# The constants and shift products of a feed-forward stage are prepared inside the last two attention pairs

## The chip, the cores and the metric

The kernel runs on one core of one Trainium2 chip. The metric is device time in microseconds from the first to the last instruction of the core, as a median of runs. Engines are named TensorE (PE in the profile), VectorE (DVE), ScalarE (ACT), GpSimd (POOL) and SyncE (SP), whose queue here issues nearly all DMAs.

## The reference

A pre-norm transformer block in fp32 on x of 8 x 1024 x 256:

```python
xn = layernorm(layernorm(x)) * gamma
q, k, v = heads(xn @ Wq), heads(xn @ Wk), heads(xn @ Wv)      # 16 heads of 64
q, k = rotary(q) * 64 ** -0.5, rotary(k)
kt = k @ W_bilinear[head]
x = x + merge(softmax(q @ kt.T) @ v) @ Wo
h = layernorm(layernorm(x)) * g1 + b1n
h = gelu(h @ ternary(w1).T + b1)
h = layernorm(h) * g2 + b2n
out = x + h @ ternary(w2).T + b2
```

`ternary(w)` is `clip(round(w * s), -1, 1) / s` with `s = 1 / mean(|w|)`. The shifts b1n and b2n pass through the ternary weights, so each becomes one row: `b1n @ ternary(w1).T` is added to b1, and `b2n @ ternary(w2).T` to b2. The scale `1 / s` (alpha) is folded into the gains and into these rows.

## The kernel before

There are three blocks: a prologue, the attention and the feed-forward stage. A block ends when all engines have ended it.

The attention walks over T = 64 pairs (8 batches of 8 pairs of heads). `span(k, t, b)` is one pair; the engines run their own copies of it and meet in semaphores. Spans 2 to 49 are a hardware loop, and the others are written out, the last two (k = 62 and 63, called pair 62 and pair 63 below) among them. A span has four quarters `q`. In each, TensorE interleaves the scores of this pair (four key tiles, two heads, parts 0 to 3 at `score`) with `max_score`, the scores of the next pair from which VectorE takes row maxima (`reduce_max`, L711), so that the maxima are known before the exponentials; the three banks X[0], X[1] and M take turns for those. Then come the projections of the pair after next (none in pairs 62 and 63), and at the end of the quarter the products of the probabilities with v (L971, "PV" below). ScalarE takes the exponentials (L538) and seeds the score banks with the negated maxima (`seed`, L509). GpSimd adds up the probabilities over key tiles (L459), seven additions for each half. Pair 63 has no next pair, so no maxima.

The sums of a pair are made by TensorE from these added tiles in the next span's quarter 0 (`sums`, L841), copied by ScalarE, turned into columns by a DMA (`sum_columns`, L344), inverted by VectorE (`invert`, L600, in quarter 2), and stored and loaded back as rows (`store_inverse`, `load_inverse`). VectorE multiplies z with them two spans later (`norm_z`, L607), and SyncE stores z (`store_z`, L337). For the last pair, half 1's additions are VectorE's (`add_last`, n = 9 to 15), TensorE sums each half into all rows (`sums_last`, L852), and VectorE takes the reciprocal and the product (`norm_last`, L613, L624).

The feed-forward weights are prepared beside this: SyncE loads wo, w1 and w2 in pair 62 (`ffn_in`, L375) and z's first two tiles (L377), VectorE takes the row sums of |w1| and |w2| (`row_sums`, L670) at the end of pair 62; in pair 63 come the mean (L931 on TensorE), the three scale steps, `ternary(0)` and `ternary(1)` (L653 to L655, three steps each over 128x2048), ScalarE's copy of wo's high part (L562) and VectorE's low part (L683). SyncE's instructions stand in the order of its `span`: swaps, `store_z`, the loads of pair 62, `sum_columns`, `max_rows`, `max_seeds`, `store_inverse`, `load_inverse`.

The feed-forward block first loads six constants (L1069), widens the two shifts to 128 equal columns per tile (L1159), scales the gains (L1161), multiplies the wide shifts with W1 and W2 (L1251, L1255) and folds the products into the bias rows (L1167, L1170). Then 64 tiles of 128 rows go through a software pipeline with the steps LOAD, SPLIT (z into a high and a low part, ScalarE L1119 and VectorE L1208), Y_MADE (z @ Wo, L1265, 24 products), UP, GATE, DOWN and RES.

## Time and profile before

| | |
|---|---|
| median of 3 runs | 3535.55 us (3535.48 to 3536.8) |
| the profiled execution | 3532.18 us, its span 3530.2 us |
| TensorE busy | 3433.8 us, 97% |
| VectorE, ScalarE, GpSimd busy | 2690.6, 2309.4, 2619.9 us |
| mean granted TensorE clock | 0.991 of full speed |
| HBM read and written | 219.55 MB and 62.12 MB |

The busy times are of the whole span, in which attention takes the first 2974 us or so and the feed-forward stage the rest. A granted clock of 1.0 is 2.4 GHz, 0.5 is 1.2 GHz. In the timelines, a row is a run of equal instructions: start, how long they took together, engine, line, operation, tiles, count, and in brackets the idle time before it with what ended it. fp32 matrix products show as two passes each.

### The profile page before, as it was taken

Reading aid. Unit: us, or ns where it says so; the run is one execution under the profiler, and the core shown is the slowest. Engines: PE = TensorE matmul, PEld = TensorE weight load, DVE = VectorE, ACT = ScalarE, POOL = GpSimd, SP = SyncE. Lnnn points to the kernel's source line nnn. Section 1 sums busy time; section 2 is a strip of 40 time slices with the busy share of each in tenths; the row PEclk is TensorE's granted clock in tenths of the full one; section 3 lists DMA queues with packets and bytes.
Section 4 is the critical chain, followed back from the end, with each engine's and each line's share of the span. In section 5 each row is a group of like instructions: output and inputs, shape, how many; then the busy total and the mean of one; then the engine's idle time right before and its main releaser. Section 6 shows DMA issues by size and latency. Waiting matters only on the chain. (4 is left out here: it accounts for less than half of the span.)

```text
span 3530.2 us, 71270 instructions
## 1 busy us (share of the span) xinstructions
PE 3433.8 (97%) x21150; PEld 2213.1 (63%) x21150; DVE 2690.6 (76%) x4441; ACT 2309.4 (65%) x4402; POOL 2619.9 (74%) x1279
## 2 busy tenths in 40 slices
PE   6999999999999999999999999999999996999999
PEld 4655555555555555555555555566666663888888
DVE  6677777777777767777777777777777776899998
ACT  2666666767666767766666666667666674555555
POOL 2888888888888888888888888888888893222222
PEclk8999999999999999999999999999999998999999
DMA  5223332233333232332233333233322232333332
GB/s 199 81 93 117 100 98 91 93 113 100 99 98 117 100 101 94 115 100 99 94 116 100 100 100 112 100 100 100 118 91 90 71 111 71 92 97 98 98 97 68
DMA packets 255232, 355.81 MB, mean 101 GB/s; under 512 B 40236, under 2 KB 163628, under 8 KB 250412
## 3 DMA queue, kind: packets, MB, share of 16 engines
q1 hardware_dynamic: 245676, 343.35, 29.5%
q10 hardware_dynamic: 9216, 8.39, 0.7%
q8 instruction: 156, 2.56, 0.3%
q14 instruction: 184, 1.51, 0.1%
HBM read 219.55 MB, written 62.12 MB: 80 GB/s over the span
## 5 line engine op out<-in xcount | busy, mean ns | idle before, releaser
L459 POOL TENSOR_TENSOR prob_sum<-prob_sum,prob 128x1024 f32<-128x1024 f32 x762 | 1874.6, 2460 | 292.9 <-ACT prob L538 242.9
L538 ACT ACTIVATE prob<-scores 128x512 f32<-128x512 f32 x2048 | 1072.9, 600 | 377.7 <-PE scores L783 365.8
L711 DVE TENSOR_REDUCE row_max<-max_scores 128x1 f32<-128x512 f32 x1536 | 987.2, 683 | 429.9 <-PE max_scores L829 413.7
L971 PE MATMUL attn_out<-prob,v 128*64 128x512 f32 x4096 | 935.3, 598 | 0.0
L774 PE MATMUL scores<-q_hi,k_hi 64*128 64x512 f32 x2048 | 776.8, 416 | 10.4 <-ACT scores L509 6.6
L783 PE MATMUL scores<-q_lo,k_hi 64*128 64x512 f32 x2048 | 750.2, 395 | 0.0
L779 PE MATMUL scores<-q_hi,k_lo 64*128 64x512 f32 x2048 | 747.5, 394 | 1.8 <-issue 1.8
L971 PEld LDWEIGHTS attn_out<-prob,v 128*64 128x64 f32 x4096 | 271.3, 136 | 548.4 <-issue 546.7
L829 PE MATMUL max_scores<-k_hi,q_hi 64*128 64x512 f32 x1536 | 575.7, 427 | 6.5 <-DVE rows L701 2.7
L509 ACT ACTIVATE scores<-neg_max_seeds 128x512 f32<-128x512 f32 x1024 | 553.4, 603 | 11.6 <-DMA neg_max_seeds<-neg_max_halves 11.6
L774 PEld LDWEIGHTS scores<-q_hi,k_hi 64*128 64x128 f32 x2048 | 376.6, 185 | 282.6 <-issue 158.7
L790 PE MATMUL scores<-neg_max,ones_rows 64*128 64x512 f32 x1024 | 399.3, 392 | 0.0
L783 PEld LDWEIGHTS scores<-q_lo,k_hi 64*128 64x128 f32 x2048 | 374.4, 185 | 25.4
L459 POOL TENSOR_TENSOR prob_sum<-prob 128x1024 f32<-128x1024 f32 x127 | 304.7, 2399 | 102.7 <-ACT prob L538 102.7
L779 PEld LDWEIGHTS scores<-q_hi,k_lo 64*128 64x128 f32 x2048 | 358.2, 185 | 17.5
L1104 POOL TENSOR_TENSOR up_scale<-veps_b,halfpow 128x1 f32<-128x1 f32 x64 | 35.1, 549 | 426.7 <-DVE up_biased L1233 402.5
L711 DVE TENSOR_REDUCE row_max<-shared 128x1 f32<-128x512 f32 x512 | 347.6, 679 | 0.0
L465 POOL TENSOR_TENSOR rows<-rows 128x1024 f32<-128x1024 f32 x128 | 304.6, 2380 | 27.9 <-DMA rows<-rows 27.9
L829 PEld LDWEIGHTS max_scores<-k_hi,q_hi 64*128 64x128 f32 x1536 | 264.8, 185 | 51.6 <-DVE row_max L711 20.4
L901 PE MATMUL shared<-xt_batch,w_group 128*128 128x512 f32 x768 | 217.1, 419 | 10.7 <-issue 7.7
L829 PE MATMUL shared<-k_hi,q_hi 64*128 64x512 f32 x512 | 201.6, 394 | 0.3
L790 PEld LDWEIGHTS scores<-neg_max,ones_rows 64*128 64x128 f32 x1024 | 188.9, 184 | 16.5
(146 smaller groups left out, 4881.4 us busy)
## 6 DMA issues: line engine op xcount, KB each, us to landing
rows<-rows SPq DMA_DIRECT2D x512, 128.0 KB, 2.0
neg_max_seeds<-neg_max_halves SPq DMA_DIRECT2D x128, 512.0 KB, 4.0
w_group<-w_parts SPq DMA_DIRECT2D x30, 1536.0 KB, 6.9
attn_normalised<-z_stage SPq DMA_DIRECT2D x128, 256.0 KB, 2.1
v<-attn_normalised SPq DMA_DIRECT2D x64, 512.0 KB, 4.1
sum_inverted_rows<-sums_inverted SPq DMA_DIRECT2D x126, 256.0 KB, 4.9
x_turned_parts<-x_tile_parts SPq DMA_DIRECT2D x49, 256.0 KB, 3.0
xt_batch<-x_turned_parts SPq DMA_DIRECT2D x7, 1792.0 KB, 10.6
```

Of the source, the lines that this page charges most:

```text
L459: nc.gpsimd.tensor_tensor(sums_of(k, half), a, prob[:, n % RING, :, :], ALU.add).then_inc(added, 1)
L465: nc.gpsimd.tensor_tensor(rot[x][:, :], rot[x][:, :], swapped[x][:, :], ALU.add).then_inc(rot_made[x], 1)
L509: nc.scalar.activation(S[e][i][:, :], seeds[:, h, e, :], ACT.Copy).then_inc(seeded[e], 1)
L538: nc.scalar.activation(prob[:, n % RING, e, :], S[e][n % 2][:, :], ACT.Exp).then_inc(exped[e], 1)
L711: nc.vector.reduce_max(mx[1 - u][:, e, n // 2, n % 2:n % 2 + 1], bank_of(e, jj)[:, :], axis=AX.X)\
L774: nc.tensor.matmul(out, KH[u][rows(e), keys], QH[u][rows(e), q], start=n % 4 >= SEEDED, stop=False, skip_group_check=True)
L779: nc.tensor.matmul(out, KL[u][rows(e), keys], QH[u][rows(e), q], start=False, stop=False, skip_group_check=True)
L783: last = nc.tensor.matmul(out, KH[u][rows(e), keys], QL[u][rows(e), q], start=False, stop=n % 4 < SEEDED, skip_group_check=True)
L790: nc.tensor.matmul(out, onesr[rows(e), :], NM[rows(e), q], start=False, stop=True, skip_group_check=True).then_inc(s_made[e], 1)
L829: nc.tensor.matmul(bank_of(e, jj)[:, :], QH[v][rows(e), tile * P:(tile + 1) * P], KH[v][rows(e), cols(part)], start=True, stop=True).then_ ...
L901: last = nc.tensor.matmul(out, w[:, wp, kt, base:base + P], XT[:, xp, kt, cols(c)], start=m == 0, stop=m == len(order) - 1)
L971: nc.tensor.matmul(O[rows(e), :], V[k // 2 % 2][:, j, col:col + DH], prob[:, n % RING, e, :], start=j == 0, stop=j == 7).then_inc(pv_made[ ...
```

## The change

- SyncE loads the six constants (the two shifts, the two gains, both bias rows) in pair 62, after z's tiles and ahead of `sum_columns`; before, one was loaded in pair 63 and five in the next block. The identity is no longer loaded again.
- VectorE's `row_sums` moves from quarter 3 of pair 62 to its quarter 2, behind `invert`; the mean, the scale steps and `ternary(0)` move to the end of pair 62. `ternary(1)` is in quarter 0 of pair 63, `invert(T - 2)`, wo's low part and the gains in quarter 1, the folds in quarters 2 and 3.
- ScalarE's copy of wo's high part moves to pair 62, quarter 3, ahead of the max row. In quarter 0 of pair 63 it widens the shifts (ten activations of 128x128).
- TensorE makes the shift products in quarters 1 and 2 of pair 63, each ahead of PV.
- The last pair's half 1: VectorE adds n = 9 to 14, and tile 15 goes to `sums_last(1)` as a second operand. The sums are made in X[1] and M.
- SyncE no longer waits for the stores of z at the end of the attention block, but at the start of the next one, ahead of its loads.

The diff, cut:

```diff
                     for dst, src in ffn_in:
                         sp.dma_start(dst, src).then_inc(raw_in, 16)
-                    for dst, src in next_loads[1:]:
+                    for dst, src in next_loads:
                         sp.dma_start(dst, src).then_inc(next_in, 16)
-                if k == T - 1:
                     wait(sp, lo_made[Q], T)
                     at_rest()
-                    for dst, src in next_loads[:1]:
-                        sp.dma_start(dst, src).then_inc(next_in, 16)
+                    for dst, src in late_loads:
+                        sp.dma_start(dst, src).then_inc(late_const, 16)
...
                     store_z(t, t, h)
-            for h in two:
-                wait(sp, z_stored[h], 16 * T)
...
-                    if k == T - 1 and q == 0:
+                    if k == T - 2 and q == 3:
                         act.wait_ge(raw_in, 48)
                         nc.scalar.activation(wo_parts[0], wo_raw, ACT.Copy).then_inc(wo_made, 1)
+                    if k == T - 1 and q == 0:
+                        act.wait_ge(late_const, 16 * len(late_loads))
+                        wait(act, l_made, 4 * (T - 1))
+                        for shift, wide, tiles in ((shift1, wide1, KT), (shift2, wide2, HID // P)):
+                            for i in range(tiles):
+                                nc.scalar.activation(wide[:, i, :], ones_full[:, :], ACT.Copy, scale=shift[:, i:i + 1]).then_inc(widened, 1)
...
+            def weight_scales():
+                dve.wait_ge(ffn_total, 1)
+                link(nc.vector.tensor_scalar(wmean[:, :], X[0][:, 0:2], 1.0 / (DIM * HID), EPS, ALU.mult, ALU.max), 1)
+                link(nc.vector.reciprocal(wscale[:, :], wmean[:, :]), 2)
+                link(nc.vector.reciprocal(alpha[:, :], wscale[:, :]), 3)
+
+            def out_weights():
+                dve.wait_ge(wo_made, 1)
+                nc.vector.tensor_tensor(wo_parts[1], wo_raw, wo_parts[0], ALU.subtract).then_inc(tern_made, 1)
+
+            def scale_gains():
+                dve.wait_ge(late_const, 16 * len(late_loads))
+                for i, gain in enumerate((gain1, gain2)):
+                    nc.vector.tensor_scalar(gain[:, :], gain[:, :], alpha[:, i:i + 1], None, ALU.mult).then_inc(gained, 1)
+
+            def fold_first():
+                for h in two:
+                    dve.wait_ge(shift_made, h + 1)
+                    part = bias1r[:, h * HALF:(h + 1) * HALF]
+                    nc.vector.scalar_tensor_tensor(part, X[h][:, :], alpha[:, 0:1], part, ALU.mult, ALU.add).then_inc(folded, 1)
+
+            def fold_second():
+                dve.wait_ge(shift_made, 3)
+                nc.vector.scalar_tensor_tensor(bias2r[:, :], M[:, 0:DIM], alpha[:, 1:2], bias2r[:, :], ALU.mult, ALU.add)\
+                    .then_inc(folded, 1)
+
             def last_weights(q):
                 if q == 0:
-                    dve.wait_ge(ffn_total, 1)
-                    link(nc.vector.tensor_scalar(wmean[:, :], X[0][:, 0:2], 1.0 / (DIM * HID), EPS, ALU.mult, ALU.max), 1)
-                    link(nc.vector.reciprocal(wscale[:, :], wmean[:, :]), 2)
-                    link(nc.vector.reciprocal(alpha[:, :], wscale[:, :]), 3)
-                    ternary(0)
+                    ternary(1)
                 if q == 1:
-                    ternary(1)
-                    dve.wait_ge(wo_made, 1)
-                    nc.vector.tensor_tensor(wo_parts[1], wo_raw, wo_parts[0], ALU.subtract).then_inc(tern_made, 1)
-                    dve.wait_ge(tern_made, 3)
+                    invert(T - 2)
+                    out_weights()
+                    scale_gains()
+                if q == 2:
+                    fold_first()
+                if q == 3:
+                    fold_second()
...
-                    if q == 2 and k >= 1:
+                    if q == 2 and 1 <= k < T - 1:
                         invert(t - 1)
+                    if k == T - 2 and q == 2:
+                        row_sums()
                     if k == T - 2 and q == 3:
-                        row_sums()
+                        weight_scales()
+                        ternary(0)
                     if k == T - 1:
                         last_weights(q)
                         for n in range(4 * q, 4 * q + 4):
-                            if n > 8:
+                            if 8 < n < 15:
...
+            dve.wait_ge(tern_made, 3)
+            dve.wait_ge(gained, 2)
+            dve.wait_ge(folded, 3)
...
             def sums_last(h):
+                out = (X[1], M)[h]
                 if h:
-                    pe.wait_ge(added_last, 7)
-                    pe.wait_ge(ffn_scaled, 3)
+                    pe.wait_ge(added_last, 6)
+                    pe.wait_ge(folded, 3)
                 else:
-                    wait(pe, l_copied, T - 1)
                     wait(pe, added, 14 * (T - 1) + 7)
+                    pe.wait_ge(folded, 2)
                 for e in two:
-                    nc.tensor.matmul((M, X[0])[h][rows(e), :], ones[:, :], sums_of(T - 1, h)[:, e, :], start=True, stop=True)\
+                    if h:
+                        nc.tensor.matmul(out[rows(e), :], ones[:, :], prob[:, 15 % RING, e, :], start=True, stop=False, skip_group_check=True)
+                for e in two:
+                    nc.tensor.matmul(out[rows(e), :], ones[:, :], sums_of(T - 1, h)[:, e, :], start=not h, stop=True, skip_group_check=True)\
                         .then_inc(l_made, 1)
+
+            def shift_first():
+                pe.wait_ge(tern_made, 1)
+                pe.wait_ge(widened, KT)
+                pe.wait_ge(ffn_scaled, 1)
+                wait(pe, l_copied, T - 1)
+                wait(pe, nm_hi, 2 * T)
+                for h in two:
+                    for i in range(KT):
+                        last = nc.tensor.matmul(X[h][:, :], wide1[:, i, :], W1[:, i, h * HALF:(h + 1) * HALF].bitcast(F),
+                                                start=i == 0, stop=i == KT - 1)
+                    last.then_inc(shift_made, 1)
+
+            def shift_second():
+                pe.wait_ge(tern_made, 2)
+                pe.wait_ge(widened, KT + HID // P)
+                for i in range(HID // P):
+                    last = nc.tensor.matmul(M[:, 0:DIM], wide2[:, i, :], W2[:, i, :].bitcast(F), start=i == 0, stop=i == HID // P - 1)
+                last.then_inc(shift_made, 1)
...
-                    if k == T - 1 and q == 0:
-                        pe.wait_ge(ffn_sum, 2)
-                        nc.tensor.matmul(X[0][:, 0:2], ones_full[:, :], rowabs[:, :], start=True, stop=True).then_inc(ffn_total, 1)
+                    if k == T - 1 and q == 1:
+                        shift_first()
+                    if k == T - 1 and q == 2:
+                        shift_second()
...
+                    if k == T - 2 and q == 3:
+                        pe.wait_ge(ffn_sum, 2)
+                        wait(pe, x_red[1], 16 * T)
+                        wait(pe, x_red[0], 16 * T)
+                        nc.tensor.matmul(X[0][:, 0:2], ones_full[:, :], rowabs[:, :], start=True, stop=True).then_inc(ffn_total, 1)
...
-            for dst, src in ((shift1[:, :], b1), (shift2[:, :], b2),
-                             (gain1[:, :], g1.partition_broadcast(P)), (ident[:, :], ident_in),
-                             (gain2[:, :], g2.partition_broadcast(P)), (bias2r[:, :], bias2.partition_broadcast(P))):
-                sp.dma_start(dst, src).then_inc(const, 16)
+            for h in two:
+                sp.wait_ge(z_stored[h], 16 * T + CREDIT)
...
-            nc.vector.memset(ones[:, :], 1.0).then_inc(widened, 1)
-            dve.wait_ge(widened, 1)
-            dve.wait_ge(const, CONSTS)
-            for shift, wide, tiles in ((shift1, wide1, KT), (shift2, wide2, HT)):
-                for k in range(tiles):
-                    nc.vector.tensor_scalar(wide[:, k, :], ones[:, :], shift[:, k:k + 1], None, ALU.mult).then_inc(widened, 1)
-            for k, gain in enumerate((gain1, gain2)):
-                nc.vector.tensor_scalar(gain[:, :], gain[:, :], alpha[:, k:k + 1], None, ALU.mult).then_inc(widened, 1)
-            dve.wait_ge(widened, 1 + KT + HT + 2)
-
-            def fold():
-                for h in two:
-                    dve.wait_ge(shift_made, h + 1)
-                    nc.vector.scalar_tensor_tensor(bias1r[:, h * 512:(h + 1) * 512], H[h][:, :], alpha[:, 0:1],
-                                                   bias1r[:, h * 512:(h + 1) * 512], ALU.mult, ALU.add).then_inc(folded, 1)
-                dve.wait_ge(shift_made, 3)
-                nc.vector.scalar_tensor_tensor(bias2r[:, :], D[:, 0:DIM], alpha[:, 1:2], bias2r[:, :], ALU.mult, ALU.add)\
-                    .then_inc(folded, 1)
-                dve.wait_ge(folded, 3)
-
             def step(j, q):
-                if q == Y_MADE:
-                    fold()
...
-            pe.wait_ge(const, CONSTS)
-            pe.wait_ge(widened, 1 + KT + HT)
-            for h in two:
-                for k in range(KT):
-                    last = nc.tensor.matmul(H[h][:, :], wide1[:, k, :], W1[:, k, h * 512:(h + 1) * 512].bitcast(F),
-                                            start=k == 0, stop=k == KT - 1)
-                last.then_inc(shift_made, 1)
-            for k in range(HT):
-                last = nc.tensor.matmul(D[:, 0:DIM], wide2[:, k, :], W2[:, k, :].bitcast(F), start=k == 0, stop=k == HT - 1)
-            last.then_inc(shift_made, 1)
-
...
+        ffn_consts = gain1, gain2, bias1, bias2r, shift1, shift2, W1, W2
+        late_loads = [(shift1[:, :], a["ln1_b"]), (shift2[:, :], a["ln2_b"]), (gain1[:, :], a["ln1_g"].partition_broadcast(P)),
+                      (gain2[:, :], a["ln2_g"].partition_broadcast(P)), (bias2r[:, :], a["bias2"].partition_broadcast(P)),
+                      (bias1, a["bias1"].partition_broadcast(P))]
+        next_loads = []
```

## Rows read from the trace of the kernel before

**Rows 1.** Timeline, TensorE, pairs 62 and 63 and the stage's start.

```profile
2921.77 0.33 PE L834 MATMUL max_scores<-ident,neg_max_cols 128*128 128x128 f32 x1 [1.29 <-DVE neg_max_cols L690]
2922.03 3.65 PE L971 MATMUL attn_out<-prob,v 128*64 128x512 f32 x16
...
2955.58 3.60 PE L971 MATMUL attn_out<-prob,v 128*64 128x512 f32 x16
2964.65 1.97 PE L852 MATMUL max_scores<-prob_sum,ones 128*64 128x512 f32 x4 [5.46 <-DVE prob_sum L665]
2986.77 6.12 PE L1251 MATMUL up_bank<-w_group,ln_shift_wide 128*128 128x512 f32 x8 [20.15 <-DVE ln_shift_wide L1159]
```

**Rows 2.** Timeline, VectorE, the same stretch.

```profile
2913.30 0.25 DVE L600 RECIPROCAL sum_inverted<-sum_cols 128x16 f32<-128x16 f32 x1
2916.46 1.29 DVE L711 TENSOR_REDUCE row_max<-max_scores 128x1 f32<-128x512 f32 x2 [2.90 <-PE max_scores L829]
...
2921.63 4.47 DVE L670 TENSOR_REDUCE ffn_row_rowabs<-rows 128x1 f32<-128x2048 f32 x2
2932.02 4.98 DVE L607 TENSOR_TENSOR z_stage<-z_stage,sum_inverted_rows 128x512 f32<-128x512 f32 x2 [5.92 <-DMA sum_inverted_rows<-sums_inverted]
...
2946.97 3.39 DVE L653 TENSOR_SCALAR rows<-rows,ffn_row_scale 128x2048 f32<-128x2048 f32 x1
2950.39 1.23 DVE L654 TENSOR_SCALAR rows<-rows 128x2048 f32<-128x2048 f32 x1
...
2952.79 2.28 DVE L683 TENSOR_TENSOR xt_batch<-rows,xt_batch 128x2048 fp32r<-128x2048 f32 x1
...
2956.57 8.02 DVE L665 TENSOR_TENSOR prob_sum<-prob_sum,prob 128x1024 f32<-128x1024 f32 x6
...
2969.70 3.35 DVE L613 RECIPROCAL neg_max_seeds<-max_scores 128x512 f32<-128x512 f32 x1
2973.09 0.69 DVE L624 TENSOR_TENSOR z_stage<-attn_out,neg_max_seeds 128x512 f32<-128x512 f32 x1
...
2986.54 1.01 DVE L1161 TENSOR_SCALAR ln_gain_rows<-ln_gain_rows,ffn_alpha 128x256 f32<-128x256 f32 x2
2987.58 1.23 DVE L1208 TENSOR_TENSOR zn_lo<-v,zn_hi 128x1024 fp32r<-128x1024 f32 x1
2990.56 0.75 DVE L1167 SCALAR_TENSOR_TENSOR rows<-up_bank,ffn_alpha,rows 128x512 f32<-128x512 f32 x1 [1.75 <-PE up_bank L1251]
```

**Rows 3.** Windows: stretch, length, busy time of each engine, PEclk, DMA share, GB/s.

```profile
2968.00:2990.00 22.00, 3.23 (x4) 1.51 (x5) 10.08 (x18) 2.00 (x2) 0.10 (x1) 0.50 0.26 69
```

**Rows 4.** Waits of SyncE's queue, 2890 to 3000 us: total, times, longest.

```profile
SPq L433 <- DMA attn_normalised<-z_stage: 1.6, 1, 1.6
```

**Rows 5.** Chain that ended last, the first y: start, us.

```profile
2996.34 2.89 PE y_bank L1265 x24
```

**Rows 6.** Timeline, ScalarE, the two pairs and the stage's start.

```profile
2922.13 0.27 ACT L515 ACTIVATE neg_max_rows<-max_scores 8x128 fp32r<-8x128 f32 x1 [0.97 <-PE max_scores L834]
2922.31 2.13 ACT L509 ACTIVATE scores<-neg_max_seeds 128x512 f32<-128x512 f32 x4
...
2933.02 1.95 ACT L562 ACTIVATE xt_batch<-rows 128x2048 fp32r<-128x2048 f32 x1
...
2977.40 2.00 ACT L1119 ACTIVATE zn_hi<-v 128x1024 fp32r<-128x1024 f32 x2 [21.97 <-ACTq L1112]
```

**Rows 7.** DMA issues, 2890 to 3000 us: count, KB each, median us to landing.

```profile
x_in<-in_x SPq DMA_DIRECT2D x3, 128.0 KB, 4.0
```

**Rows 8.** Timeline, SyncE's issues in pair 62.

```profile
2900.27 7.44 SPq L377 DMA_DIRECT2D v<-attn_normalised  x2
2907.89 1.58 SPq L344 DMA_DIRECT2D sum_cols<-sum_rows  x1
...
2914.38 0.36 SPq L332 DMA_DIRECT2D neg_max_seeds<-neg_max_halves  x1
```

**Rows 9.** Windows with the DMA rate (last column), pair 62 and the constants' load.

```profile
2911.00:2912.00 1.00, 1.00 (x12) 0.96 (x9) 1.00 (x2) 0.93 (x2) 1.00 (x2) 1.00 1.20 289
...
2983.00:2984.00 1.00, 0.00 (x0) 0.00 (x0) 0.00 (x0) 0.00 (x0) 0.00 (x0) 0.50 0.94 145
```

More of the change, by code:

```diff
@@ L177, in adds_by, with attention @@
     return 7 * (n // 8) + max(n % 8, 1)
-def attention(nc, x, xt_scr, w_scr, z_scr, inv_scr, nm_scr, w_out, late, late_in, stage, XT, W, V, WB, prob, space, ident, gam, alpha, ffn_in, ffn_parts, next_loads):
+def attention(nc, x, xt_scr, w_scr, z_scr, inv_scr, nm_scr, w_out, late, late_in, stage, XT, W, V, WB, prob, space, ident, gam, alpha, ffn_in, ffn_parts, next_loads, late_loads, ffn_consts, z_stored):
     with ExitStack() as ctx:
@@ L232, in attention @@
             "last_sums_inverted"))
[L233 to L234 removed]
+        next_in, raw_in, late_const = sem("next_in2"), sem("ffn_raw_in"), sem("ffn_consts_in")
+        widened, shift_made, folded, gained = (sem(f"ffn_{n}") for n in ("shifts_widened", "shifts_made", "shifts_folded", "gains_scaled"))
         x_in, x_stored = sem("x_in2"), [sem(f"x_stored2{u}") for u in two]
@@ L612, in norm_last @@
                 wait(dve, l_made, 4 * (T - 1) + 2 * h + 2)
-                nc.vector.reciprocal(seeds[:, 0, h, :], (M, X[0])[h][:, :]).then_inc(last_inv, 1)
+                nc.vector.reciprocal(seeds[:, 0, h, :], (X[1], M)[h][:, :]).then_inc(last_inv, 1)
                 dve.wait_ge(last_inv, h + 1)
@@ L1325, in build @@
         alpha = sb("ffn_alpha", [P, 2], F)
+        gain1, gain2, bias2r = sb("ln1_gain_rows", [P, DIM], F), sb("ln2_gain_rows", [P, HID], F), sb("bias2_rows", [P, DIM], F)
+        shift1, shift2 = sb("ln1_shift_cols", [P, KT], F), sb("ln2_shift_cols", [P, HID // P], F)
         w_out = ctx.enter_context(nc.semaphore("w_out"))
+        z_stored = [ctx.enter_context(nc.semaphore(f"z_stored{h}")) for h in range(2)]
         FW = DIM * HID // P
```

29 lines of the change are left out of this document (8 added, 21 removed).

## The prediction

> **What bounds the kernel now.** I read the page first, for the shape of the whole. TensorE is busy 97% of 3530.2 us and its granted clock is full in nearly all slices; besides the first slice only the 34th of 40 falls out (2912 to 3001 us, 0.8), and it holds most of the last two attention pairs and the step into the feed-forward stage. The diff touches nothing before pair 62, so everything is decided there. The profiled execution took 3532.18 us, 3.4 under the median 3535.55; the sum below is a difference, and I put it on the median.
>
> Then the timelines of that stretch, engine by engine. TensorE's last products with v (PV, here) of pair 62 begin at 2922.03, those of pair 63 at 2955.58, ending about 2959.2 [rows 1]. VectorE is behind by then: it waited 5.92 us for the inverse rows at 2932.02, ran without a break from there, did the sum additions of 1.3 us, six of them in 8.02 up to 2964.6, and ended its last product at 2973.8 [rows 2]. So the end of attention is VectorE's. TensorE idles, and its clock is at 0.50 from 2968 to 2990 [rows 3]. After it comes the gap in which no tile work is done: SyncE waits 1.6 us for the store of z to land [rows 4], the next block starts and loads its constants, the shift products wait 20.15 us for the wide shifts and run from 2986.77 at half clock [rows 1], and the first y runs from 2996.34 to 2999.2 [rows 5]. That is 25.4 us from VectorE's last product to the end of the first y. From there on the tiles follow each other in a fixed rhythm, so what that point moves, the end moves.
>
> **Part 1: the step between stages.** Constants, widening, shift products and folds leave it. What remains in series: the block's start, ACT's split of z, VectorE's low part, then y. ACT's split started 3.6 us after VectorE's last product [rows 2, 6]; without the 1.6 us wait it is 2.0, if nothing else ends the block later. The wait itself moves to SyncE's queue in the new block, ahead of the x loads: the store is issued within 0.5 us of the product and lands 1.6 us later [rows 4], and an x load needs 4.0 [rows 7], so x is there at about +6.5, before y ends. One split is 1.05 us (2.00 for two), the low part 1.23 plus about 0.1 of hand-over [rows 2, 6]: y starts at +4.4. TensorE has idled some 8 us by then, and in this trace it comes out of its idling at 0.50 [rows 3]; 24 products took 2.9 at full clock [rows 5], so I take 5.9. First y ends at +10.3 instead of +25.4: 15.1 us saved. The old kernel gave its slow microseconds to the shift products (6.12 for eight passes of 512 columns [rows 1]); now they fall on the first tiles, and I take 1 us more for those behind the first y (bounds 0 and 2.9, a second y wholly at half clock).
>
> **Part 2: pair 62, the queue and the row sums.** This is what speaks against the change. SyncE now issues z's two loads, then six constant loads, and only then the column sums (L344). The constants are 1280 KB and a few bytes. Before, the sum columns were issued at 2907.89 behind 4 MB of weights and z, with SyncE held 7.44 us in two issues, so the queue was backed up [rows 8]; the engines moved 289 GB/s up to 2912 [rows 9]. The columns must have landed by 2913.30, for VectorE's reciprocal ran there at once [rows 2]. With 1280 KB ahead of them at 290 GB/s they land 4.5 us later, about 2917.5. Bounds: nothing, if the small load overtakes, and 9 us at 145 GB/s, the rate of the constants at 2983 [rows 9].
>
> The reciprocal (invert) stands in VectorE's order before the row sums, which are moved ahead of quarter 3's maxima. So: 2917.5, + 0.25 + 4.5 for the two row sums (4.47) = 2922.2 for the first maximum of quarter 3, which was at 2916.46 [rows 2]. All maxima share three banks, TensorE stops at the fourth, and it already waited 1.29 us for the last of them [rows 1]; no slack. Pair 62 ends 5.7 us later. If the columns come in time, it is 2913.55 + 4.5 − 2916.46 = 1.6. ACT's copy of the output weights (1.95) moves into that stall, before the max row; ACT is free there, and the seeds (2.13) follow in time since everything behind is late as well [rows 6]. The maxima's own DMA chain shifts too: the seed load issued at 2914.38 [rows 8] goes at about 2919 and, 512 KB at 290 GB/s and 2 us of way, lands about 2923; ACT reads it after the max row of 2922.13 [rows 6] + 5.7.
>
> On the queue the Trainium skill (DMA: Bandwidth & Descriptors, queues, rings and completion order) says that each DMA engine consumes descriptors in ring order. By that the columns wait for the constants, the 5.7; if it were not so, 1.6.
>
> **Part 3: pair 63, TensorE.** Added: shift_first, 4 instructions in 8 passes of 512 columns, and shift_second, 8 instructions in 16 passes of 256. The first took 6.12 at half clock, so 3.1 at full; a PV set of 16 passes of 512, two at a time, took 3.65 [rows 1]. 3.4 each, 6.8 us. The mean's product moves but does not grow (0.3). PV would end at 2959.2 + 6.8 + 5.7 = 2971.7. sums_last(1) then has two sets instead of one, 1.9 at full clock, about 2973.8.
>
> **Part 4: pair 63, VectorE.** ACT's ten wide shifts of 128x128 I take at 0.27 each, the price of the 8x128 copy, 2.7 us; 1.95 for 2048 columns bounds them at 0.12 from below [rows 6]. They stand after quarter 0, beside the PV of that quarter, in the room that the copy of 1.95 leaves; 0.8 us more than that, of which 0.3 may show. VectorE starts ternary(0) once the mean is there: PV's end 2925.7, + 0.3 product, + 0.2 hand-over, + 0.6 for three small steps = 2926.8, + 5.7 = 2932.5. Then, in order: ternary(0), 3 steps. Such a step is 1.23 alone and up to 3.39 beside GpSimd's additions [rows 2]; GpSimd has run dry there (its sums of pair 63 start after the late scores), so two alone and one beside, 5.9 (bounds 3.7 and 9.5). z norm 5.0. ternary(1) 10.0 (bounds 3.7 and 10). Reciprocal 0.25, output weights 2.28 alone; I add one wait for GpSimd, 4.3. Gains 1.0. Folds: 0.75 twice and, half as wide, some 0.5 once, 2.0. Six additions of 1.33, 8.0, the seventh is what TensorE now sums. z norm 1.4, twice the 0.69 of such a product; reciprocal and product twice, 3.35 + 0.69 each, 8.1 [rows 2]. Sum 45.9; + 0.3 for waiting on the last probabilities: it ends at 2978.7, 4.9 after the old end. TensorE's 2973.8 lies just inside. So both engines have about the same length, and the pair has no slack left on either.
>
> **Sum.** 15.1 − 1.0 − 4.9 = 9.2; TensorE stands still about 5 us in quarter 3 of pair 62, as long as the wait of 5.46 after which its clock was low [rows 1, 3]: I take 0.4 for it. Net 8.8 us: 3526.7.
>
> **Rivals.** (a) *The columns are not held by the constants.* 1.6 in place of 5.7, VectorE ends 4.1 earlier, though its ternary steps then meet GpSimd (up to + 3.6): gain 9.7 to 13, 3524 in the middle. For it: 64-byte packets are few. Against: SyncE was held in its issues. 0.20. (b) *The clock drops in the stall.* TensorE goes on at half rate in the quarter that already is late and in PV after it; a low stretch of 4 to 7 us of work costs 2 to 3.5, and the constants at a lower rate another 2: gain 3 to 6, 3531. For it: 5.46 of idling was enough once; against: TensorE has some work at both ends of this stall. 0.22. The Trainium skill (TensorE: Matmul & The Clock Gate, the HAM clock gate) has the slow state as the default that only activity lifts; by that rule alone this case comes out, as far as the stall counts as idle, and the trace agrees for the wait of 5.46 [rows 1, 3]. (c) *The first y waits for something else*, such as its x or the start of TensorE in the new block, which 20 us of waiting hid before [rows 1]. 3 to 6 us of the 15 go: gain 3 to 6, 3531. 0.08. (d) *Slower.* Low clock from the stall on through pair 63: every us of it costs half a us of TensorE, which has no slack; from 18 us of low clock on, 9 us are eaten and the kernel is slower. Price at 26 us of it, 4 us slower, 3540. The trace shows 0.50 for 22 us, but with 3 us of work in it [rows 3]. 0.08. (e) The forecast's own case, gain 6.5 to 11.5: 0.42.
>
> **How the numbers follow.** A change of 0.2%, 7.1 us, is about what a measurement of this kernel can tell from none. Faster by more: all of (a), 0.36 of (e), 0.06 of (b) and (c): 0.62. Within: the rest of those, 0.30. Slower by more: (d), 0.08. The range takes (a)'s better end and (b)'s worse: 3520.5 to 3533.
>
> **What would show it.** After: the first maximum of quarter 3 of pair 62 some 5.7 us after its old place, with a wait for the sum columns before the reciprocal and the row sums just behind; PV of pair 62 late by the same; shift products of 3.4 each with full clock in pair 63; VectorE's last product 4.9 later; then 4.4 us to the first y, not 22. Wrong would be: low clock in pair 62's last quarter, ternary steps all at 3.3, or a first y that starts later than 6 us after VectorE's last product.

## The result and the profile after

The changed kernel takes 3526.26 us, the median of 11 runs (3521.93 to 3532.51); the kernel before, run beside it on the same chip, 3535.43 (3533.05 to 3539.16, 11 runs). The ratio is 0.9974, with a 95% interval of 0.9965 to 0.9984: 9.2 us, or 0.26%, faster. Forecast were 3526.7 us and a gain of 8.8.

The profiled execution of the changed kernel is its slowest, 3532.51 us (span 3530.7), so its absolute times can't be laid beside those of before. Both kernels have the same code up to pair 62, and yet this execution came there 7.1 us later; the records show the clock lower in the first 100 us (0.86 and 0.77 in its two halves, 0.90 and 0.86 before) and the same from there on. I therefore measure each stage from one instruction that both kernels have just ahead of the change: VectorE's small neg_max_cols at the end of quarter 1 of pair 62, the anchor. It starts at 2903.76 before and at 2910.82 after.

In us behind the anchor, the maxima of quarter 3 being taken as done when neg_max_cols starts (the last row of the changed kernel is another execution, run e5):

| kernel | reciprocal of the sum columns | last maxima of quarter 3 done | VectorE's last product ends | first x_after_attn starts | second | span ends |
|---|---|---|---|---|---|---|
| before | 9.54 | 17.78 | 70.02 | 95.49 | 102.13 | 626.4 |
| after | 16.18 | 27.89 | 79.79 | 88.73 | 95.36 | 619.9 |
| after, e5 | 15.28 | 26.36 | 78.28 | 86.88 | 93.52 | 618.4 |

Attention ends 9.8 us later (8.3 in e5), and the step between the stages is 16.5 us shorter (16.9). The end comes 6.5 us earlier (8.0), which lies in the interval of the ratio. Each side is larger than forecast, 9.8 for 4.9 and 16.5 for 15.1 less 1. So the medians meet the forecast of 8.8 and the stages stay under it by 0.8 to 2.3.

VectorE's timeline after, for [rows 2]; its last three columns are instruction, count and the wait ahead of it.

```profile
2927.00 0.25 DVE L606 RECIPROCAL sum_inverted<-sum_cols 128x16 f32<-128x16 f32 x1 [6.54 <-DMA sum_cols<-sum_rows]
2927.17 4.42 DVE L676 TENSOR_REDUCE ffn_row_rowabs<-rows 128x1 f32<-128x2048 f32 x2
2931.50 1.28 DVE L742 TENSOR_REDUCE row_max<-max_scores 128x1 f32<-128x512 f32 x2
...
2938.71 0.17 DVE L721 TENSOR_REDUCE neg_max_cols<-row_max 128x8 f32<-128x16 f32 x1
...
2943.80 1.29 DVE L659 TENSOR_SCALAR rows<-rows,ffn_row_scale 128x2048 f32<-128x2048 f32 x1
2945.12 1.23 DVE L660 TENSOR_SCALAR rows<-rows 128x2048 f32<-128x2048 f32 x1
2946.38 3.33 DVE L661 TENSOR_SCALAR w_group<-rows 128x2048 fp32r<-128x2048 f32 x1
2949.74 5.53 DVE L613 TENSOR_TENSOR z_stage<-z_stage,sum_inverted_rows 128x512 f32<-128x512 f32 x2
...
2977.48 3.94 DVE L671 TENSOR_TENSOR prob_sum<-prob_sum,prob 128x1024 f32<-128x1024 f32 x3 [1.40 <-ACT prob L538]
...
2989.92 0.69 DVE L630 TENSOR_TENSOR z_stage<-attn_out,neg_max_seeds 128x512 f32<-128x512 f32 x1
2993.38 2.36 DVE L1242 TENSOR_TENSOR zn_lo<-v,zn_hi 128x1024 fp32r<-128x1024 f32 x2 [2.77 <-ACT zn_hi L1175]
2999.55 0.42 DVE L1249 TENSOR_TENSOR x_after_attn<-y_bank,x_in 128x256 f32<-128x256 f32 x1 [3.81 <-PE y_bank L1288]
```

The first line is the new wait: VectorE stands 6.54 us for the sum columns, and the maxima of quarter 3 begin only behind the row sums. The last three lines are the new step between the stages: 2.77 us for ScalarE's split of z, the low part, and 3.81 us until the first y is there. TensorE's timeline shows what the wait did to it, beside [rows 1].

```profile
2932.23 0.79 PE L866 MATMUL max_scores<-k_hi,q_hi 64*128 64x512 f32 x1 [7.61 <-DVE row_max L742]
...
2935.81 0.62 PE L827 MATMUL scores<-neg_max,ones_rows 64*128 64x512 f32 x1
...
2937.35 0.39 PE L827 MATMUL scores<-neg_max,ones_rows 64*128 64x512 f32 x1
...
2956.68 3.70 PE L904 MATMUL max_scores<-w_group,x_tile_normed 128*128 128x512 f32 x8
...
2968.13 3.72 PE L912 MATMUL shared<-w_group,prob_sum 128*128 128x256 f32 x16
...
2984.81 1.03 PE L893 MATMUL shared<-prob_sum,ones 128*64 128x512 f32 x4
2994.66 2.08 PE L1288 MATMUL y_bank<-xt_batch,zn_hi 128*128 128x256 f32 x8 [8.82 <-DVE zn_lo L1242]
2996.53 1.91 PE L1288 MATMUL y_bank<-xt_batch,zn_lo 128*128 128x256 f32 x8
2998.24 1.27 PE L1288 MATMUL y_bank<-xt_batch,zn_hi 128*128 128x256 f32 x8
```

It idles 7.61 us and then, for 4.9 us, does passes of 512 columns in 0.62 us each, which take 0.39 otherwise, as they do again from 2937.35. The windows give the clock (columns as in [rows 3]):

```profile
2918.00:2920.00 2.00, 2.00 (x17) 1.34 (x15) 1.94 (x4) 1.93 (x5) 1.91 (x1) 1.00 1.19 290
2920.00:2922.00 2.00, 2.00 (x12) 0.58 (x10) 0.45 (x1) 2.00 (x5) 1.83 (x2) 1.00 0.84 158
2922.00:2924.00 2.00, 2.00 (x14) 1.00 (x12) 0.00 (x0) 0.22 (x2) 1.83 (x2) 1.00 0.87 204
2924.00:2932.00 8.00, 0.62 (x5) 0.18 (x1) 5.00 (x4) 1.05 (x2) 3.90 (x2) 0.68 0.48 159
2932.00:2936.00 4.00, 3.77 (x18) 2.98 (x20) 3.20 (x6) 1.68 (x3) 0.98 (x1) 0.50 0.00 0
2936.00:2940.00 4.00, 2.81 (x16) 1.49 (x14) 1.52 (x4) 3.30 (x4) 3.75 (x2) 0.86 0.00 0
```

TensorE is at the lower of its levels, 0.50, from 2932 to 2936, and back at 0.86 as the mean of the next window. And the last column shows the constants: the DMA engines move 290 GB/s while they still serve the weights and z, and 158 to 204 GB/s in the next 4 us, in which they come to the constants. From there to the landing of the sum columns, 2924 to 2927, it is 165, 346 and 234 in windows of 1 us; the 159 of the fence is the mean of a window in which they also stand idle. SyncE's issues, for [rows 8]:

```profile
2908.24 7.59 SPq L380 DMA_DIRECT2D v<-attn_normalised  x2
2915.95 3.15 SPq L384 DMA_DIRECT2D ln_shift_cols<-in_ln_b  x2
2919.14 0.91 SPq L384 DMA_DIRECT2D ln_gain_rows<-in_ln_g  x2
2920.09 0.43 SPq L384 DMA_DIRECT2D bias_rows<-in_bias  x1
2920.56 0.54 SPq L384 DMA_DIRECT2D rows<-in_bias  x1
2921.28 0.64 SPq L347 DMA_DIRECT2D sum_cols<-sum_rows  x1
```

The sum columns are issued 10.46 us behind the anchor instead of 4.13 ([rows 8] and the anchor at 2903.76). Half of this delay of the issue is the first line of the constants: two loads of 1 and 4 KB hold the queue for 3.15 us.

### The profile page after: what moved, and what is told of

Read it like the earlier page. It is cut to its first block and busy times, and to the rows that moved or that the text cites. A ratio compares the mean times of both kernels' runs of the same rounds, so it can differ in the third digit from the quotient of the medians.

```text
span 3530.7 us, 71278 instructions
## 1 busy us (share of the span) xinstructions
PE 3439.5 (97%) x21154; PEld 2220.5 (63%) x21154; DVE 2691.1 (76%) x4429; ACT 2312.7 (66%) x4412; POOL 2622.0 (74%) x1279
```

## Experiments

All are compared with the kernel before on the same chip. "Stages" below are spans behind the anchor, from one profiled execution each; the change against before is given as medians and as stages.

| run | median us | before us | ratio, 95% | median gain | gain by the stages |
|---|---|---|---|---|---|
| changed kernel | 3526.26 | 3535.43 | 0.9965 to 0.9984 | 9.2 | 6.5 |
| e1 constants behind the seeds' load | 3515.77 | 3538.04 | 0.9926 to 0.9953 | 22.3 | 15.5 |
| e2 row sums back | 3520.55 | 3538.04 | 0.9936 to 0.9963 | 17.5 | 12.4 |
| e3 both | 3520.26 | 3538.04 | 0.9934 to 0.9962 | 17.8 | 15.5 |
| e4 store wait back | 3526.37 | 3538.04 | 0.9956 to 0.9980 | 11.7 | 8.0 |
| e5 changed kernel again | 3525.74 | 3536.71 | 0.9951 to 0.9978 | 11.0 | 8.0 |
| e6 kernel before again | 3536.20 | 3536.71 | 0.9989 to 1.0007 | 0.5 | 0.2 |
| e7 only the loads of the change | 3526.28 | 3536.71 | 0.9956 to 0.9977 | 10.4 | 9.8 |
| e8 e1 with unused products | 3517.41 | 3536.71 | 0.9928 to 0.9955 | 19.3 | 17.8 |
| e9 e1, last tile on VectorE | 3521.14 | 3536.19 | one run | 15.1 | 14.2 |
| e10 constants from ScalarE's queue | 3527.16 | 3536.19 | one run | 9.0 | 9.9 |
| e11 constants right behind the columns | 3521.70 | 3536.19 | one run | 14.5 | 14.9 |
| e12 e1 again | 3520.34 | 3536.19 | 0.9941 to 0.9968 | 15.9 | 15.0 |

**e1, the constants a few issues later.** SyncE issues them behind the first load of the seeds in pair 62, so that nothing small waits for them.

```diff
                     for dst, src in next_loads:
                         sp.dma_start(dst, src).then_inc(next_in, 16)
-                    wait(sp, lo_made[Q], T)
-                    at_rest()
-                    for dst, src in late_loads:
-                        sp.dma_start(dst, src).then_inc(late_const, 16)
...
                 if prep:
                     max_seeds(t, 0)
+                if k == T - 2:
+                    wait(sp, lo_made[Q], T)
+                    at_rest()
+                    for dst, src in late_loads:
+                        sp.dma_start(dst, src).then_inc(late_const, 16)
+                if prep:
                     max_rows(t, 1)
```

> The changed kernel, but SyncE issues the six constant loads after the first seed load of pair 62 instead of ahead of the sum columns. My theory: the profile of the changed kernel lost 8.0 us in quarter 3 of pair 62, 6.4 of it by the sum columns that stood in the queue behind 1280 KB of constants and 1.6 by the row sums, and 2 more by the low clock after the stall. Here only 1.6 stay: the reciprocal runs without a wait, quarter 3's first maximum comes 1.6 us after its place in the kernel before, TensorE keeps its full clock, and the time is 5 to 7 us under the changed kernel, 3520 (VectorE's ternary steps then meet GpSimd, up to 3 us of it are lost again). Rival, the row sums or the 4 MB of weights and z make the stall: 3526, and the reciprocal still waits some 6 us.

3515.77 us, 22.3 under before. The reciprocal ran at 9.57 behind the anchor (before: 9.54), quarter 3's maxima ended 1.3 us later than before (the row sums alone; rival (a) had 1.6), and attention 1.0 later. So all but 1.0 of the 9.8 us that attention lost in the changed kernel were the constants in front of the columns, and what followed from it. TensorE's granted clock is 1.00 through this stretch. The stages give 15.5, less than the median's 22.3; e12 is the repeat.

**e2, the row sums where they were**, the constants still in front:

```diff
-                    if k == T - 2 and q == 2:
-                        row_sums()
                     if k == T - 2 and q == 3:
+                        row_sums()
                         weight_scales()
```

> The changed kernel, but the row sums are back in quarter 3 of pair 62, behind its maxima; the constant loads stay where the change put them. My theory: the columns still come 6.5 us late and hold quarter 3 by about 3.7 us, but not the 4.4 of the row sums behind them; these now end some 0.8 us after the last PV, so TensorE waits that long for the mean's product. Stall 3.7 + 0.8 in place of 8.0, and the clock may stay up: 3.5 to 5.5 us under the changed kernel, 3522. Rival, the late columns alone set the place of everything behind and the row sums are hidden: 3526.

3520.55, 17.5 under before. VectorE's timeline of e2:

```profile
2920.56 0.25 DVE L606 RECIPROCAL sum_inverted<-sum_cols 128x16 f32<-128x16 f32 x1 [5.63 <-DMA sum_cols<-sum_rows]
...
2926.94 0.17 DVE L721 TENSOR_REDUCE neg_max_cols<-row_max 128x8 f32<-128x16 f32 x1
2927.03 4.47 DVE L676 TENSOR_REDUCE ffn_row_rowabs<-rows 128x1 f32<-128x2048 f32 x2
```

The reciprocal is as late as in e5 (15.27 and 15.28 behind the anchor), but the maxima follow at once and end 3.9 us later than before, where e5's end 8.6 later. Attention ends 4.1 later instead of 8.3. So the late columns alone cost 4, and the row sums put right behind them another 4. The expectation that the clock may stay up was wrong: TensorE waited only 2.32 us for the maxima, and yet it was granted 0.50 from 2923 to 2926. From the first to the last of quarter 3's maxima this run lost 1.1 us against before.

**e3, both edits.**

> The changed kernel with the constant loads after the first seed load and the row sums back in quarter 3. My theory: nothing holds quarter 3 of pair 62, TensorE waits about 0.8 us for the row sums after the last PV, in place of 1.6 in the kernel with the loads moved alone: 1 us under that one, 3519. Rival, row sums earlier are better than later once the queue is free: 1 to 2 us above it.

3520.26; the stages give 15.5, just as e1. Quarter 3's maxima are in time (17.81 against 17.78 before), yet attention ends at 70.90, as in e1 (71.01). With the columns in time, the place of the row sums is worth nothing that these runs show; it costs only where the columns are late.

**e4, the wait for z's store back at the end of the attention block.**

```diff
+            for h in two:
+                wait(sp, z_stored[h], 16 * T)
             for u in two:
                 wait(sp, x_stored[u], 16 * ((T - PAIRS) // 2))
...
-            for h in two:
-                sp.wait_ge(z_stored[h], 16 * T + CREDIT)
```

> The changed kernel, but SyncE waits for the stores of z at the end of the attention block again, not at the start of the next. My theory: the block ends when the last store has landed, so ScalarE's split starts 1.6 us later behind VectorE's last product (3.3 in place of 1.7) and the time is 1.6 us over the changed kernel, 3527.9. Rival, the wait has only changed its place, since x waits for it either way: 3526.3.

3526.37. The stage shows what the prediction counted:

```profile
2989.20 2.36 DVE L1241 TENSOR_TENSOR zn_lo<-v,zn_hi 128x1024 fp32r<-128x1024 f32 x2 [4.38 <-ACT zn_hi L1174]
2996.01 0.42 DVE L1248 TENSOR_TENSOR x_after_attn<-y_bank,x_in 128x256 f32<-128x256 f32 x1 [4.44 <-PE y_bank L1287]
...
3001.15 0.42 DVE L1248 TENSOR_TENSOR x_after_attn<-y_bank,x_in 128x256 f32<-128x256 f32 x1 [0.29 <-PE y_bank L1287]
```

The low part starts 1.6 us later (idle 4.38 for 2.77), the first x_after_attn 2.3 later than in the changed kernel (11.19 us behind the last product for 8.94). But the second follows after 5.1 us instead of 6.6, since its y fell into full clock, and nothing is left of it: the span is 618.4 as in e5. The wait's place is worth 1.6 us where it stands and nothing measurable at the end.

**e5 and e6, each kernel again.**

> The changed kernel as it is, for its stages on the chip of this group of runs. Its profiled execution was at the slow end of its own runs because the stretch ahead of pair 62 was 5 to 7 us longer. My theory: counted from the end of the maxima of quarter 1 in pair 62, the first y ends 6.5 to 8.5 us earlier than in the kernel before, the stall in quarter 3 included, and the rest of the difference of the medians is variation ahead of that point. Rival: the change moves something ahead of pair 62 too, and that stretch is shorter each time.

> The kernel before as it is. My theory: the ratio to the kernel before has 1 in its interval, and pair 62 starts some 3 us later than in the profile shown, 2876 in place of 2873 for the reciprocal of pair 61, since that profile was under its median by 3. Rival: it starts at 2873 as before, and then the medians contain something that the stages do not show.

The kernel before against itself gives 0.9998 (0.9989 to 1.0007). The changed kernel gives 11.0 us for the 9.2 of the result. Behind the anchor, e5's first x_after_attn starts 8.6 us earlier than before; the changed kernel's first profile has 6.8. In e6 the anchor lies at 2906.84, 3.1 us later than in the profile of before, as expected, and the stages behind it are the same within 0.4 us up to the end.

**e7, only the loads.** The kernel before, with its six constants loaded in pair 62 as in e1 (the identity's load is left out, as in the change) and nothing else of the change: the widening, shift products, folds and the store's wait stay in the step.

```diff
-            for dst, src in ((shift1[:, :], b1), (shift2[:, :], b2),
-                             (gain1[:, :], g1.partition_broadcast(P)), (ident[:, :], ident_in),
-                             (gain2[:, :], g2.partition_broadcast(P)), (bias2r[:, :], bias2.partition_broadcast(P))):
-                sp.dma_start(dst, src).then_inc(const, 16)
...
             dve.wait_ge(widened, 1)
-            dve.wait_ge(const, CONSTS)
```

> The kernel before with one part of the change alone, the six constant loads in pair 62, behind the first seed load; widening, shift products, folds, weights and sums stay where they were. My theory: the widening starts when the block starts, 6.4 us earlier than 2984.57, and all behind it follows: 6.4 us faster, 0.18%. Rival, the block's start waits for something else and the loads were half hidden: 2 to 3 us.

3526.28, 10.4 under before: as much as the whole change where it stands. TensorE's timeline and windows of e7:

```profile
2979.33 5.16 PE L1242 MATMUL up_bank<-w_group,ln_shift_wide 128*128 128x512 f32 x8 [13.36 <-DVE ln_shift_wide L1151]
2984.33 3.62 PE L1246 MATMUL down_bank<-w_group,ln_shift_wide 128*128 128x256 f32 x16
2987.60 1.31 PE L1256 MATMUL y_bank<-xt_batch,zn_hi 128*128 128x256 f32 x8
```

```profile
2968.00:2990.00 22.00, 10.67 (x43) 7.51 (x44) 12.65 (x22) 2.00 (x2) 0.10 (x1) 0.67 0.18 60
2990.00:2996.00 6.00, 4.17 (x34) 3.96 (x34) 3.24 (x8) 1.33 (x2) 1.26 (x2) 1.00 0.40 113
```

The shift products wait 13.36 us instead of the 20.15 of [rows 1], and the first x_after_attn starts 7.7 us earlier. The shift products take the low clock on themselves, and both first tiles run at full clock. Before, the second one did not:

```profile
3002.53 1.91 PE L1265 MATMUL y_bank<-xt_batch,zn_lo 128*128 128x256 f32 x8
```

That group takes 1.12 us in e7, which by the second x_after_attn is another 1.5 us.

**e8, e1 with unused TensorE products** (five behind the last sums, three at the block's start, results never read), to keep the clock up over the step.

```diff
             sums_last(1)
+            for i in range(5):
+                nc.tensor.matmul(S[0][0][:, :], ident[:, :], sums_of(T - 1, 0)[:, 0, :], start=True, stop=True)
...
+            for i in range(3):
+                nc.tensor.matmul(H[0][:, :], ident[:, :], W1[:, 0, 0:512].bitcast(F), start=True, stop=True)
```

> The changed kernel with the loads behind the first seed load, and eight further products of 128x512 on TensorE whose results are not used, five after the last sums and three at the start of the next block, so that TensorE does not idle before the first y. My theory: the first y runs at full clock (2.9 in place of about 4.5 us) and the second, which ran at a low one too, in 3; 2 to 4 us under the kernel with the loads later. Rival: the low clock of the first tiles is hidden by the latencies of the first tiles, no difference; or the further products delay the first y by up to 2 us.

```profile
2976.60 2.81 PE L1286 MATMUL up_bank<-w_group,ident 128*128 128x512 f32 x6 [2.08 <-PEq L181]
2978.86 1.51 PE L1294 MATMUL y_bank<-xt_batch,zn_hi 128*128 128x256 f32 x8
2980.21 1.12 PE L1294 MATMUL y_bank<-xt_batch,zn_lo 128*128 128x256 f32 x8
```

The first y's groups take 1.51 and 1.12 us, where the changed kernel's took 2.08 and 1.91, and the step is 7.5 us instead of 9.5 in e1 and 8.6 in e12, which is the same kernel. The granted clock is 1.00 up to 2984. The expectation held for the first y (2.9 us) and not for the second, which took 4.2: the clock is at 0.50 from 2986 to 2988. The gain is 2 to 3 us in the stages; the median, 3517.41, does not separate it from e1's 3515.77 and e12's 3520.34.

**e9, tile 15's sum back on VectorE** (on top of e1: seven additions, and one operand for TensorE's sums). It asks whether VectorE is what ends last.

```diff
-                            if 8 < n < 15:
+                            if n > 8:
...
-                    pe.wait_ge(added_last, 6)
+                    pe.wait_ge(added_last, 7)
...
-                    if h:
-                        nc.tensor.matmul(out[rows(e), :], ones[:, :], prob[:, 15 % RING, e, :], start=True, stop=False, skip_group_check=True)
```

> The kernel with the loads behind the first seed load, but the last pair's tile 15 is added by VectorE again and the second half's sums have one operand. My theory: VectorE is the one that ends last in pair 63 (it ended at 2974.1 and TensorE's last sums at 2969.4), so one more addition of 1.3 us ends attention 1.0 to 1.3 us later, counted from the end of the maxima of quarter 1 in pair 62 (71.0 becomes 72.2). Rival: TensorE's sums, now 0.9 us shorter, were the ones waited for, and it comes out even.

Attention ends at 72.32, 1.3 us behind e1 and 1.1 behind e12: one addition. It is VectorE, and handing one addition to TensorE is worth about that.

**e10, the constants from ScalarE's queue**, at the start of quarter 2 of pair 62.

```diff
+                    if k == T - 2 and q == 2:
+                        wait(act, lo_made[Q], T)
+                        for dst, src in late_loads:
+                            act.dma_start(dst, src).then_inc(late_const, 16)
```

> The changed kernel, but the six constant loads are issued by ScalarE at the start of quarter 2 of pair 62, on its own queue; SyncE issues the sum columns as early as in the kernel before. My theory, the order in the queue holds the columns: they land at most 1 to 2 us late, since the engines are shared but the columns have few bytes, and quarter 3 loses 1.6 to 3 us. Rival, the bytes on the shared DMA engines hold them whichever queue they come from: the reciprocal still waits 5 us or more. A third thing would be seen as well: if issuing takes ScalarE long, quarter 2's exponentials are late by up to 5 us.

```profile
2911.60 0.87 ACTq L528 DMA_DIRECT2D ln_shift_cols<-in_ln_b  x2
...
2913.95 0.45 ACTq L528 DMA_DIRECT2D rows<-in_bias  x1
2914.53 0.60 ACT L489 ACTIVATE z_stage<-attn_out 128x512 f32<-128x512 f32 x1 [4.07 <-issue]
```

The reciprocal runs at 13.50, in time by neither theory nor as late as behind the constants (15.3 to 16.2); VectorE itself was ready for it at 10.9 and waited 2.59 us for the columns. SyncE issued the columns at 4.67 behind the anchor (4.13 before), so their place in its queue was right; they landed late all the same, behind constants that another queue had brought to the same DMA engines. The two z loads ahead of them in SyncE's queue took 14.2 us to land, for 11.5 in e12. And the issuing held ScalarE: six loads took it 2.8 us, and its z copy starts 1.6 us later behind the anchor than before (5.86 for 4.26). Of the idle 4.07 us in the row, 2.45 are there before as well. Attention ends 6.2 later than before. How much of it is the engines and how much ScalarE, this run does not part.

**e11, the constants right behind the sum columns**, ahead of all the rest:

```diff
                 if k >= 1:
                     sum_columns(t - 1)
+                if k == T - 2:
+                    wait(sp, lo_made[Q], T)
+                    at_rest()
+                    for dst, src in late_loads:
+                        sp.dma_start(dst, src).then_inc(late_const, 16)
```

> The changed kernel with the constant loads directly behind the sum columns, still ahead of the max rows and the first seed load. My theory: only the columns mattered; the seed load has 4 us to spare, so pair 62's maxima end 1.3 us after their place in the kernel before, as with the loads behind the seed load (19.1 us after those of quarter 1), and the first y ends 15 us earlier. Rival: the seeds of pair 63 come too late and ScalarE and TensorE wait at the start of pair 63 by some us.

The reciprocal runs at 9.93, attention ends at 71.33, the span is 611.5, as in e1 and e12. One place in the queue is enough; that the maxima's seeds then stand behind 1280 KB costs nothing that these stages show.

**e12, e1 again**, since its 22.3 us were more than its stages gave.

> The kernel with the loads behind the first seed load again, timed on another chip. Its stages showed 15.5 us, its median was 22.3 under the kernel before. My theory: the stages are right, and the difference of the medians comes down towards them, 15 to 19. Rival: the 22 repeat, so that something that the profiled executions do not show gives 5 us or more.

3520.34, a gain of 15.9, and 15.0 by the stages. Its VectorE and its SyncE:

```profile
2917.05 0.25 DVE L608 RECIPROCAL sum_inverted<-sum_cols 128x16 f32<-128x16 f32 x1 [0.22 <-DMA sum_cols<-sum_rows]
2917.22 4.42 DVE L678 TENSOR_REDUCE ffn_row_rowabs<-rows 128x1 f32<-128x2048 f32 x2
```

```profile
2911.72 1.55 SPq L347 DMA_DIRECT2D sum_cols<-sum_rows  x1
...
2918.67 0.84 SPq L415 DMA_DIRECT2D ln_shift_cols<-in_ln_b  x2
```

The wait of 6.54 is 0.22, and the same two small loads take 0.84 us to issue, not 3.15, since the queue ahead of them has emptied.

## Why the prediction was right, and where its sizes were off

The forecast was right in the time and in most of the mechanism: the step between the stages gave more than attention lost, and attention lost it where it was said, at the sum columns. One part of the mechanism was not as forecast. The prediction named a low clock in the last quarter of pair 62 as a sign of being wrong, and that sign came: it had put TensorE's clock in that stall at 0.4 us, and the runs show 0.50 for 4.9 us of work. Two terms were off in opposite directions, Part 1 by 1.4 to 1.8 us and Part 2, with the clock, by 3.0 to 4.5 (9.8 and 8.3 for 4.9 and 0.4). That the medians lie within 0.4 us of the forecast is in part luck: the stages alone give 6.5 and 8.0.

**Part 1 was right and 1.4 to 1.8 us too small.** The first y ends 8.9 us behind VectorE's last product (after; 8.6 in e5), for 10.3 forecast. It starts 4.05 us behind it, forecast 4.4, and takes 4.85 us for 5.9: the clock came back within the first y. Of the 1 us more for the tiles behind, 0.2 is seen (9.8 lost and 16.5 saved leave 6.7, and the span shows 6.5), 0.6 in e5. The prediction had read the old kernel as done with its low clock at the shift products; it was not. The old kernel was granted 0.50 again from 3002 to 3004, and the low part of its second y took 1.91 us, as in the changed kernel. So there was little to lose there: from the first x_after_attn to the second it is 6.6 us in both. The place of the store's wait is worth its 1.6 us in the stage (e4).

**Part 2 is the term that was mis-sized:** 5.7 us late were forecast, 10.1 came (8.6 in e5). Its chain held, step by step, from other numbers. (1) The constants ahead of the columns: 4.2 us from 2913.30 to 2917.5, taken at 290 GB/s; measured 6.6 and 5.7. Two things that the prediction did not have are seen, and the runs do not part them. The rate fell to 158 to 204 GB/s for 4 us, below the 290 of the weights that I had taken and above the other bound, 145, which the old kernel's row for five of these constants and the identity gave. And SyncE issued the columns 6.3 us later (5.6 in e5), half of it for two tiny loads. From issue to reciprocal it is 5.7 us (5.6 in e5), little more than the 5.3 of e12. In e5 the DMA engines were only 38 to 56% busy from 2915 to 2919, so there they were not the limit all the time; in e10 the columns were issued in time and still landed some 4 us late, so the bytes count too. (2) The row sums: forecast and measured alike. The first maximum of quarter 3 moved by 6.6 + 4.5 − 3.2 = 8.0, the 3.2 being what lay between the reciprocal and that maximum before. (3) From the first to the last of these maxima it took another 2.1 us (1.5 in e5), in which TensorE was at half clock; 4.9 us of work at half clock make 2.4. That is rival (b), and it came with both its parts: 2.1 us by the clock, for 2 to 3.5, and 1.5 to 2.4 by constants that held the columns longer than forecast, for 2. Its gain of 3 to 6 was passed all the same (6.5 and 8.0), by what Part 1 gave more. e1, e3 and e12, at a granted clock of 1.00 there, have neither the wait nor this loss.

The Trainium skill (DMA: Bandwidth & Descriptors, queues, rings and completion order) says that a DMA engine takes descriptors in ring order. The traces agree: the same small load is 5.7 to 6.6 us late behind the constants and in time ahead of them (e11, e12). It gives no price for it; the price came from the rate and the issuing.

**Part 3 held.** The two sets of shift products took 3.70 and 3.72 us for 3.4 each, at full clock. TensorE's last sums ended at 2985.84, 4.8 us ahead of VectorE's last product; 4.9 was forecast. e9 confirms that VectorE ends last.

**Part 4 held.** From ternary(0) at 2943.80 to the last product's end at 2990.61 are 46.8 us, for 46.2. ternary(0) is two steps alone and one beside GpSimd, 5.9; ternary(1) 9.9 for 10.0; output weights with the wait for GpSimd 4.3; folds 1.9 for 2.0; six additions 7.7 for 8.0. z's norm took 5.5 for 5.0, and the wait for the last probabilities 1.4 for 0.3. So of the 4.9 us by which attention ended later than forecast, 4.2 were there when ternary(0) began, and 0.6 came behind it.

**Rival (a)**, the columns not held, did not happen; e1 made it happen. It had given 9.7 to 13 us of gain. Attention then ended 1.0 to 1.2 later, near the lower end of its 0.8 to 4.4, for the ternary steps met GpSimd hardly more than in the changed kernel (1.85, 1.23 and 3.28 in e12). The stages gained 15.0 to 15.5, since the step gave more than its term. **(c)** was wrong: y started as early as its operands. **(d)** was wrong: the low clock did not last through pair 63, whose products ran at full rate.

**Open.** The median gains of e1 to e4, which share their runs of the kernel before, are 2 to 7 us above their stages, those of the changed kernel and e5 about 3 above, e8's 1.5; those of e7 and e9 to e12 lie within 1. e1's 22.3 did not repeat. The stretch ahead of the anchor differs between executions by up to 8 us (anchors from 2903.08 to 2910.82) with no order that I could see. For e1's version a gain between 15 and 22 us is what the two sets leave; 2 us, as between e1 and e8, can't be told apart here. What held the columns, the constants' rate or the place and price of their issue, is open too.

## What to carry to other kernels

When loads are moved forward into a busy stretch, list what they are put ahead of in their queue: 1280 KB in front of an 8 KB transfer that VectorE and then TensorE wait for took back half of what the move had won, and one place further back the same loads cost nothing that the stages show. A wait on an engine that others feed from is priced by the work put right behind it and by the clock that TensorE loses in it: here columns 6 to 7 us late made attention 8 to 10 us longer. To compare single profiled executions, measure from an instruction ahead of the change, not from the start.

## What the runs showed of the hardware

- Issuing was dear where the queue was backed up: two loads of 1 and 4 KB held SyncE 3.15 us right behind 4 MB (changed kernel and e5), 1.71 us with the sum columns between (e11), and 0.84 us behind an emptied queue (e12). ScalarE, with no load of its own ahead, issued the same two in 0.87 us while SyncE's 4 MB were still moving (e10). Two z loads of 512 KB held SyncE 7.4 to 7.9 us in every kernel.
- Issuing six loads from ScalarE took it 2.8 us, and the other queue did not keep them from delaying SyncE's small load, by some 4 us (e10).
- In the changed kernel the DMA engines moved 158 to 204 GB/s, 84 to 87% busy, in the 4 us in which they came to the constants (rows broadcast to 128 partitions), and 290 GB/s for the weights and z just before.
- After 7.61 us of idling TensorE was granted 0.50 for 4.9 us of work, and after a wait of 2.32 us in e2 it was granted 0.50 from 2923 to 2926, while it worked. The Trainium skill (TensorE: Matmul & The Clock Gate, the HAM clock gate) has activity as what lifts the clock; the trace agrees, 0.50 in one window of steady work and 0.86 in the next. At the step between the stages eight unused products kept the clock at 1.00, and the first y's low part behind them took 1.12 us for 1.91 (e8).
